# Two scalar-engine operations a trial in the threshold search of every tile, held-back sums, and later maxima in step 17

### What is the reference?

```python
B, S, D, H, DK, HI, DI, K = 2, 2048, 256, 16, 16, 4, 64, 128
def attn(x, w_qkv, w_o, w_qi, w_ki, w_wi):
    qkv = (x @ w_qkv.T).reshape(b, s, 3, H, DK)
    q, k, v = rope(qkv[:, :, 0]), rope(qkv[:, :, 1]), qkv[:, :, 2]
    qi = (x @ w_qi.T).reshape(b, s, HI, DI)
    ki, wi = x @ w_ki.T, x @ w_wi.T
    dots = einsum('bthd,bsd->bths', qi, ki)
    idx_scores = (relu(dots) * wi[:, :, :, None]).sum(axis=2)
    masked = where(causal, -inf, idx_scores)
    allow = the K = 128 largest of each row of masked
    scores = einsum('bthd,bshd->bhts', q, k) / sqrt(DK)
    attn = softmax(where(allow, scores, -inf))
    return einsum('bhts,bshd->bthd', attn, v).reshape(b, s, D) @ w_o.T
x = x + attn(layernorm(x))                 # float32 throughout
y = layernorm(x)
gf = sigmoid net of the mean of y over s   # 256-128-64-1, gelu
for _ in range(3):
    tf = sigmoid net of y                  # 256-256-128-64-1, gelu
    y = y + (0.1 + r * (0.7 * gf + 0.3 * tf - 0.5) * 2) * twist(y)
return x + (the last y)
```

### What does the change do?

All 30 tiles that are searched now use two ACT operations a trial: a Sign of the count, and an Identity that makes the next threshold from it with a slope and an offset. POOL works out slope and offset for the next trial from the sign alone and no longer waits for the threshold that ACT made. The slopes, halves, offsets and bases of the trials lie in tables of their own columns; the step sizes come with the table of ranks instead of memsets on POOL. A small outward margin is added to the last threshold. POOL's setting-up of a search has other operations in another order, with two fewer that wait for one another ahead of the first threshold. POOL's sums of dots are held back: a sum is done after four more trials, or when a third one falls due, or at the step's end. In step 17 the maxima begin after 0.35 of the later part of the step's list. The load of the residual input moves by one step of four.

```diff
@@ -50,9 +50,12 @@
 CYCLES = 3
 CHOOSE_US = 6 / 960
 EARLY = 3
+HOLD = 4
+GUARD = 2.0 ** -20
 DOTS_BY = 0.75
 PAIR_US = 1.6
 LATE_MAX = 0.6
+RELOAD_MAX = 0.35
 SOONER = 0.7
 
 
@@ -65,10 +68,18 @@
     return lay(np.repeat(cos, 2, axis=1)), lay(sin), lay(-sin)
 
 
+def step_sizes():
+
+
+    q = 0.25 ** np.arange(1.0, TRIALS + 2)
+    return np.append(q[:TRIALS], 2 * q[TRIALS])
+
+
 def rank_tables():
 
 
-    row = np.concatenate([-STEP * np.arange(P), -STEP * P * np.arange(NT), np.arange(RANKS) + 1.0, P * np.arange(1, NT + 1) - 2 * TOPK + 1])
+    row = np.concatenate([-STEP * np.arange(P), -STEP * P * np.arange(NT), np.arange(RANKS) + 1.0, P * np.arange(1, NT + 1) - 2 * TOPK + 1,
+                          step_sizes()])
     return np.ascontiguousarray(np.broadcast_to(row.astype(np.float32), (P, row.size)))
 
 
@@ -122,7 +133,7 @@
         if self.projects(u):
             out.append(("project", KD))
 
-        late = LATE_MAX if a and u == self.first_tile(u) else 0.0
+        late = (LATE_MAX if u == NT else RELOAD_MAX) if u in (NT, NT + 1) else 0.0
         rest = [(late + (1 - late) * (i + 0.5) / len(maxima), e) for i, e in enumerate(maxima)]
         rest += [((i + 0.3) / (len(pairs) - first), e) for i, e in enumerate(pairs[first:])]
         rest += [(DOTS_BY * (i + 0.4) / len(dots), e) for i, e in enumerate(dots)]
@@ -182,10 +193,6 @@
 
     def by_vector(self, u, j, p):
         return self.tail(u) and (2 * j + p) % 4 in ((1, 2, 3) if u >= NTB else (1, 3))
-
-    def foresees(self, u):
-
-        return self.tile(u) >= 11 or NT < u <= NT + GT
 
     def attend(self, u):
         return ((u - GT) // GT, (u - GT) % GT) if u >= GT else None
@@ -551,7 +558,8 @@
     qkD, qiD, vD, kiD, x2D = scratch
     identf, identb, hide, woT, tables = consts
     key_step, block_step, ranks = tables[:, 0:P], tables[:, P:P + NT], tables[:, P + NT:P + NT + RANKS]
-    minus_most = tables[:, P + NT + RANKS:]
+    minus_most = tables[:, P + NT + RANKS:P + NT + RANKS + NT]
+    step_table = tables[:, -TRIALS - 1:]
     st = Steps()
     with ExitStack() as ctx:
         sb = lambda n, s, d: ctx.enter_context(nc.sbuf_tensor(n, s, d))
...
@@ -635,8 +645,7 @@
         weighted = sem("weighted")
         cleared = sem("cleared")
         counted, ranged, pool_chain = sem("counted"), sem("ranged"), sem("pool_chain")
-        moved, foreseen, quarters_set = sem("moved"), sem("foreseen"), sem("quarters_set")
-        act_chain = sem("act_chain")
+        sided, moved, foreseen = sem("sided"), sem("moved"), sem("foreseen")
         consts_set, bad_done, long_way = sem("consts_set"), sem("bad_done"), sem("long_way")
         summed, causal_done, chain = sem("summed"), sem("causal_done"), sem("chain")
         bias_done, msplit_done, m_turned, mT_done = sem("bias_done"), sem("msplit_done"), sem("m_turned"), sem("mT_done")
@@ -668,7 +677,11 @@
 
         def foresights(u, k):
 
-            return TRIALS * (sum(1 for v in range(u + 1) if st.tile(v) and st.foresees(v)) - 1) + k
+            return 2 * (TRIALS * (nth(u) - 1) + k)
+
+        def turnings(u, k):
+
+            return TRIALS * (nth(u) - 1) + k
 
         def nth(u):
 
@@ -761,7 +774,7 @@
                         load_keys(1, u - NT - 1)
                     if u > GT and st.attend(u - 1)[1] == NQ - 1:
                         store(u - 1)
-                    if a and a[1] == 1:
+                    if a and a[1] == 2:
                         if a[0]:
                             sp.wait_ge(x2_out, 16 * a[0])
                         sp.dma_start(xg[:], xb[a[0] // NG, :, a[0] % NG * GT:(a[0] % NG + 1) * GT, :]).then_inc(x_in, 16)
@@ -908,8 +921,6 @@
                 dve.memset(one[:], 1.0).then_inc(consts_set, 1)
                 dve.memset(zero_bias[:], ZERO).then_inc(consts_set, 1)
                 dve.memset(nothing[:], 0.0).then_inc(consts_set, 1)
-                dve.wait_ge(consts_set, 3)
-                dve.memset(last_half[:], 0.5 ** (TRIALS + 1)).then_inc(consts_set, 1)
                 for e in st.dots(0) + st.dots(1):
                     weigh(*e)
                 for u in range(st.n):
@@ -959,53 +970,55 @@
                     ins.then_inc(pool_chain, 1)
                     pool.wait_ge(pool_chain, links[0])
 
+                def step(ins):
+
+                    links[0] += 1
+                    ins.then_inc(pool_chain, 1)
+
                 most = lambda n: 2 * TOPK - 2 - n
 
-                def set_range(u):
-
-                    n = st.width(u)
-                    pool.wait_ge(counted, COUNTS * (nth(u) - 1) + 3)
-                    link(pool.tensor_scalar(exceeds[:], sides[:, 0:2], most(n), None, ALU.is_gt))
-                    link(pool.tensor_tensor(terms[:, 0:1], exceeds[:, 0:1], exceeds[:, 1:2], ALU.subtract))
-                    link(pool.tensor_scalar(curve[:, 1:2], terms[:, 0:1], (n + 1 / 3) * STEP, None, ALU.mult))
-                    link(pool.tensor_tensor(terms[:, 1:2], exceeds[:, 0:1], exceeds[:, 1:2], ALU.add))
-                    link(pool.tensor_scalar(terms[:, 2:3], sides[:, 2:3], -SPREAD / min(n - P, MEAN_OF), None, ALU.mult))
-                    link(pool.tensor_scalar(curve[:, 0:1], terms[:, 1:2], -1.0, terms[:, 2:3], ALU.add, ALU.mult))
-                    pool.tensor_scalar(v[:, 0:1], exceeds[:, 0:1], 0.5, None, ALU.subtract).then_inc(ranged, 1)
-
-                def set_slope(u):
+                def set_slopes(u):
 
                     n = st.width(u)
                     gap = (n + 1 / 3) * STEP
                     pool.wait_ge(counted, COUNTS * (nth(u) - 1) + 3)
+                    step(pool.tensor_scalar(spread[:], sides[:, 2:3], -SPREAD / min(n - P, MEAN_OF), None, ALU.mult))
                     link(pool.tensor_scalar(exceeds[:], sides[:, 0:2], most(n), None, ALU.is_gt))
+                    step(pool.tensor_tensor(terms[:, 0:1], exceeds[:, 0:1], exceeds[:, 1:2], ALU.subtract))
                     link(pool.tensor_tensor(terms[:, 1:2], exceeds[:, 0:1], exceeds[:, 1:2], ALU.add))
-                    link(pool.tensor_scalar(terms[:, 2:3], sides[:, 2:3], -SPREAD / min(n - P, MEAN_OF), None, ALU.mult))
-                    link(pool.tensor_scalar(terms[:, 3:4], terms[:, 1:2], -1.0, terms[:, 2:3], ALU.add, ALU.mult))
-                    link(pool.tensor_scalar(bends[:], quarters[:], terms[:, 3:4], None, ALU.mult))
-                    link(pool.tensor_tensor(terms[:, 0:1], exceeds[:, 0:1], exceeds[:, 1:2], ALU.subtract))
-                    pool.tensor_scalar(minus_t[:], terms[:, 0:1], -0.5 * gap, bends[:, 0:1], ALU.mult, ALU.add).then_inc(ranged, 1)
+                    step(pool.tensor_scalar(jump[:, 0:1], terms[:, 0:1], -0.5 * gap, None, ALU.mult))
+                    link(pool.tensor_scalar(bend[:], terms[:, 1:2], -1.0, spread[:, 0:1], ALU.add, ALU.mult))
+                    pool.tensor_scalar(minus_t[:], bend[:], 0.25, jump[:, 0:1], ALU.mult, ALU.add).then_inc(ranged, 1)
+                    step(pool.tensor_scalar(bends[:], step_table, bend[:, 0:1], None, ALU.mult))
+                    step(pool.tensor_scalar(jump[:, 1:2], terms[:, 0:1], 0.25 * gap, None, ALU.mult))
+                    link(pool.tensor_scalar(middle[:], terms[:, 1:2], -1.0, None, ALU.add))
                     pool.wait_ge(ranged, nth(u))
-                    link(pool.tensor_tensor(ahead[:], minus_t[:], bends[:, 1:2], ALU.add))
-                    link(pool.tensor_scalar(scaled[:], terms[:, 0:1], 0.25 * gap, None, ALU.mult))
-                    link(pool.tensor_scalar(terms[:, 1:2], terms[:, 1:2], -1.0, None, ALU.add))
-                    link(pool.tensor_scalar(slope[:], bends[:, 0:1], terms[:, 1:2], scaled[:, 0:1], ALU.mult, ALU.add))
-                    pool.tensor_scalar(half_slope[:], slope[:], 0.5, None, ALU.mult).then_inc(foreseen, 1)
+                    step(pool.tensor_scalar(outward[:], bend[:], middle[:, 0:1], GUARD, ALU.mult, ALU.mult))
+                    pool.tensor_scalar(slopes[:, 1:2], bends[:, 0:1], middle[:, 0:1], jump[:, 1:2], ALU.mult, ALU.add).then_inc(foreseen, 1)
+                    pool.tensor_tensor(aheads[:, 1:2], minus_t[:], bends[:, 1:2], ALU.add).then_inc(foreseen, 1)
+                    look_on(u, 1)
+
+                def look_on(u, k):
+
+                    pool.wait_ge(foreseen, foresights(u, k))
+                    if k < TRIALS - 1:
+                        step(pool.tensor_scalar(halves[:, k:k + 1], slopes[:, k:k + 1], 0.5, None, ALU.mult))
+                        step(pool.tensor_tensor(bases[:, k:k + 1], aheads[:, k:k + 1], bends[:, k + 1:k + 2], ALU.add))
+                    elif k == TRIALS - 1:
+                        step(pool.tensor_tensor(guarded[:], aheads[:, k:k + 1], outward[:], ALU.add))
+                        step(pool.tensor_tensor(last_slope[:], slopes[:, k:k + 1], bends[:, k:k + 1], ALU.add))
+                        link(pool.tensor_scalar(halves[:, k:k + 1], slopes[:, k:k + 1], 0.5, bends[:, TRIALS:], ALU.mult, ALU.add))
```

(97 more changed lines are left out.)

### What did one profiled run look like?

How to read it: one execution, slowest core, us unless ns; L and a number is a source line. 1 busy time by engine, 2 the same in 40 slices (tenths; PEclk the granted TensorE clock), 3 DMA queues, 4 the chain that set the end, 5 groups by cost and what they waited for, 6 DMA issues and landing times. The chain is left out here.

```text
span 2189.0 us, 28650 instructions
## 1 busy us (share of the span) xinstructions
PE 1744.0 (80%) x8844; PEld 651.6 (30%) x8844; DVE 1580.2 (72%) x3338; ACT 1450.5 (66%) x2602; POOL 717.9 (33%) x1098
## 2 busy tenths in 40 slices
PE   7994457877788888886887778787888889958995
PEld 4552112232223222231223223222322232224332
DVE  6662567878897888955776887888678868755555
ACT  3441888878776868475887888875678738835441
POOL 5663334433553451032443443355444000000000
PEclk9997559789998999998998879998999999988997
DMA  3538421000000000013235001000000000021002
GB/s 113 174 120 159 75 29 36 10 21 20 10 10 21 18 28 10 3 28 49 40 39 112 11 19 32 11 10 9 22 1 1 1 13 9 1 61 37 0 1 77
DMA packets 81738, 78.90 MB, mean 36 GB/s; under 512 B 10368, under 2 KB 77568, under 8 KB 81456
## 3 DMA queue, kind: packets, MB, share of 16 engines
q1 hardware_dynamic: 81584, 77.05, 15.3%
HBM read 47.87 MB, written 28.57 MB: 35 GB/s over the span
## 5 line engine op out<-in xcount | busy, mean ns | idle before, releaser
L861 DVE CUSTOM_DVE_ANT_0 work<-ring,work 128x1024 bf16<-128x1024 f32 (+7 forms) x768 | 669.7, 908 | 146.7 <-PE ring L1280 143.6
L1062 ACT ACTIVATE prob<-ring 128x1024 f32<-128x1024 f32 (+3 forms) x552 | 475.7, 884 | 279.4 <-PE ring L1206 275.0
L1204 PE MATMUL ring<-Q,K 99*128 99x512 bf16 (+3 forms) x1280 | 428.0, 365 | 79.5 <-ACT prob L1062 25.5
L1280 PE MATMUL ring<-K,Q 96*128 96x512 bf16 (+3 forms) x1264 | 363.8, 378 | 122.5 <-DVE mx L861 54.6
L1023 POOL TENSOR_TENSOR sc<-sc,relu 128x512 f32<-128x512 f32 (+3 forms) x234 | 271.1, 1158 | 323.4 <-DVE relu L850 187.9
L1206 PE MATMUL ring<-maskT,hide 128*128 128x512 fp8e4 x960 | 340.6, 363 | 0.0
L1148 ACT ACTIVATE unread<-sc,small 128x256 fp8e4<-128x256 f32 (+14 forms) x240 | 301.1, 1255 | 13.4 <-POOL small L987 6.0
L1223 PE MATMUL pO<-prob,V 128*32 128x512 f32 (+3 forms) x2208 | 267.7, 559 | 17.2 <-ACT prob L1062 14.7
L1280 PEld LDWEIGHTS ring<-K,Q 96*128 96x128 bf16 x1264 | 91.7, 100 | 456.4 <-DVE mx L861 192.3
L1193 PE MATMUL ring<-kiT,qi_t 64*128 64x512 f32 (+3 forms) x624 | 178.6, 653 | 59.4 <-DMA qi_t<-qi_scratch 34.3
L1204 PEld LDWEIGHTS ring<-Q,K 99*128 99x128 bf16 x1280 | 123.0, 101 | 339.7 <-ACT prob L1062 103.3
(11 more groups left out here) (185 smaller groups left out, 2357.7 us busy)
## 6 DMA issues: line engine op xcount, KB each, us to landing
qk_parts<-stage SPq DMA_DIRECT2D x16, 768.0 KB, 7.4
K<-qk_parts SPq DMA_DIRECT2D x48, 256.0 KB, 10.2
Q<-qk_parts SPq DMA_DIRECT2D x192, 64.0 KB, 2.4
xn<-x_dram SPq DMA_DIRECT2D x8, 512.0 KB, 7.0
qi_scratch<-qi SPq DMA_DIRECT2D x8, 512.0 KB, 3.1
xg<-x_dram SPq DMA_DIRECT2D x8, 512.0 KB, 4.2
x_scratch<-xg SPq DMA_DIRECT2D x8, 512.0 KB, 3.0
x<-x_scratch SPq DMA_DIRECT2D x8, 512.0 KB, 5.4
```

What stands on the lines that cost most here:

```text
L861: dve.tensor_tensor_reduce(out=junk[:, c % 2, 0:w], in0=view(key, w), in1=bias[:, k * PW:k * PW + w], scale=1.0, scalar=-3.0e38, op0=ALU.a ...
L1062: act.activation(prob_at(u, j, p)[:, :, c0:GW], ring[slot][:, :, c0:GW], ACT.Exp, scale=float(DK) ** -0.5).then_inc(taken["exp"], 1)
L1204: mm = pe.matmul(r[:, a, c0:GW], keys(g, h, j * P, P), Q99[g % 2][:, h, c0:GW], start=True, stop=later)
L1280: mm = pe.matmul(r[:, c // 512, 0:cw], Q99[g % 2][0:KR, h, t * P:(t + 1) * P], (first_keys[:, h, :] if u == NT else keys(g, h, k * PW + c, ...
```

### How fast was the old version?

| what | before |
|---|---|
| measured time, median of 3 | 2183.75 us |
| profiled execution: its own time / its span | 2190.8 us / 2189.0 us |
| busy PE | 1744.0 us (80%) |
| busy DVE | 1580.2 us (72%) |
| busy ACT | 1450.5 us (66%) |
| busy POOL | 717.9 us (33%) |

### Faster or slower?

Change in run time: +1.2%.

The kernel after the change takes 2211.85 us (median of four runs, 2208.06 to 2216.14), against 2185.65 us for the kernel before in the same rounds: the ratio is 1.012, with a 95% interval of 1.0103 to 1.0137. It is slower by about 26 us. The prediction was 2154 us, with a range up to 2180 us.

What follows compares the result with a forecast made beforehand. The prediction took ACT to pace the kernel where the change acts, with DVE 2 to 7% behind. Its terms, 40 - 12 + 5 + 5 - 8, made about 30 us saved, giving 2154 us, range 2130 to 2180 us.

Steps and rivals of the forecast that it cites:

- The saving itself: In each old four-operation trial on ACT: 1.40 us between two counts becomes about 0.74 us, 0.66 less.
- the estimate of 100 us: ACT's time saved over 16 tiles by the shorter trials: 6.3 us a tile, about 100 us.
- 40 us of the saving: In the tiles where ACT leads, about 40 us of ACT's saving moves the end; nothing for the others.
- POOL's new waits: ACT waiting for POOL's slopes in 16 more tiles: near zero, at worst 20 us; 8 us in the sum.
- DVE's price: Held sums keep the relu buffers longer, costing DVE 10 to 15 us; 12 us in the sum.
- The other side that was named: In 28 steps with dots, held sums block DVE and PE's ring, 1.5 us more each: 2195 us; slower had chance 0.10.
- Start of a search: A shorter start of each search gives back some 5 us of 24.9 us.
- Step 17: Later maxima recover 5 us of the 14.2 us that PE waits there for the reloaded keys.

### Why was the prediction wrong?

**Main cause.** In 16 of 30 tiles the search's trials, the passes of ACT that count the scores above a threshold, began to need a slope and an offset from POOL ahead of each new threshold. POOL does its work in the order of its list, and in front there often stand the sums of index scores, 1.3 us each and up to 5 us in a row. Giving those 16 tiles their four operations on ACT back, with all else as after the change, took the kernel from 2211.85 to 2185.45 us, although ACT then had 85.6 us more to do. Turning the 16 tiles to two operations alone, by the code that existed before, took it from 2183.34 to 2248.02 us, with 158.9 us of ACT's waiting for slopes instead of 32.6.

How the loss divides between the sums in front and POOL's own operations was not measured: with no sum held back, sums ran for 93.2 of the 159.7 us that ACT waited for offsets, and 0.65 us more of POOL's work in each of 210 trials, with the sums as they were, added 71 us to the kernel after.

**The saving itself was read rightly.** A trial was forecast at 0.74 us ahead of its count instead of 1.40. In the trace after, the sign starts at 1253.63 and the count at 1254.36, so it is 0.73 us. ACT's busy time fell by 82.6 us; the estimate of 100 us also has the gaps between the operations in it.

**The step that failed: that 40 us of the saving reach the end while POOL's new waits cost next to nothing (8 us in the sum, 20 at worst).** The first half took the busy share of ACT (304 of 390 us) for its claim on the end. It holds only if the shorter chain needs nothing new, and no run shows what the shorter chain gives where it does not wait for POOL. The second half took the 32.1 us of waits in 14 tiles, expected about as much from 16 others, and cut both to a third for the held sums. With two operations in all tiles and nothing held back, the 16 tiles alone waited 134.0 us, four times the figure, and their steps grew by some 60 us.

Narrow tiles are not the reason by themselves: tiles 1 to 4 of the second batch, which are among the 14, waited 4.9 us in that run, and tiles 1 to 4 of the first batch, of the same widths, 32.4 us. The former are searched in steps of 49 to 67 us, the latter in steps of 23 to 30 us (steps 1 to 3), so trials and sums follow one another more closely there. That this is what decides is a reading which no run tested. Also, a wait of ACT is not the whole price, since exponentials stand behind the trial in ACT's order. They free slots of the ring, the buffers into which PE writes its scores, and DVE feeds on that ring. In the step that searches tile 23, one wait of ACT of 4.34 us was followed by 3.08 us on PE and 2.64 us on DVE.

**Holding sums back: DVE's price came out as forecast, its other side was not seen as a trade.** The forecast put 10 to 15 us on the relu buffers, without a row behind it. Holding back alone, on the kernel before, cost 13.9 us (9.6 to 19.7 by its interval), so the agreement is in part luck. With trials of all tiles on POOL, holding back is a gain instead, of 14 to 17 us (2225.52 us without it, 2211.85 us with it), as it cuts ACT's waits for offsets from 156.5 to 44.5 us. It moves delay from ACT to DVE (29.4 us waiting for sums) and to the next search's first pass (57.8 instead of 34.6 us). The forecast had let the hold bring ACT's waits down and had still kept the full gain of 40 us.

**The other side that was named** (held sums block DVE and PE, 2195 us) had a real mechanism at less than the price of the loss. The dependence on POOL in both directions, ACT for offsets and DVE for sums, was the one to name.

**Start of a search: near in the waits.** 5 us were forecast. ACT's waits there went from 30.9 us (24.9 and 6.0, two kinds of tile) to 26.6 us, 4.3 us less. By the diff, three of POOL's operations fewer (not two) wait there for the one before them. What that is worth at the end was not tried.

**Step 17: right in direction, too small.** 5 us were forecast of 14.2 us of PE's waiting. The later maxima, with the later load of the residual input, gave 12.3 us alone, and step 17 went from 66.7 to 50.1 us.

The parts nearly add up: -12.3 (step 17), +13.9 (hold), +26.4 (16 tiles through POOL) make +28.0 us, and +26.2 us were measured. The new code of POOL in the 14 tiles and the margin on the last threshold have what is left, which is within the spread of the runs; neither was run by itself.

### What carries over to other kernels?

Before a chain on a busy engine is shortened with help from another engine, look at what else stands in the helper's queue and how long a run of it is. Two helper operations of 0.34 us behind 5 us of sums can cost more than the operations that they save, and a low busy share of the helper (33% here) says nothing about that. The waits of tiles that use the hand-over already are a poor measure for others: look at how closely hand-overs and long items follow one another in the steps to be changed. To restrict such a hand-over to the steps where it does not wait is what these runs suggest; only the return to the kernel's old choice of tiles was measured. A rule that orders the helper's work, like holding back, should be judged together with the dependence that it serves: here it cost 14 us without it and was worth 14 to 17 us with it.

### What did the runs show of the hardware that was not expected?

**Small DVE operations stretch beside POOL's sums.** Around the start of step 22 after the change, the timeline shows DVE and then POOL:

```profile
1239.15 1.19 DVE L898 TENSOR_TENSOR mrem<-mrem,msplit 128x16 f32<-128x16 f32 x1
1240.37 0.17 DVE L897 CAST msplit<-mrem 128x16 bf16<-128x16 f32 x1
1240.58 1.12 DVE L898 TENSOR_TENSOR mrem<-mrem,msplit 128x16 f32<-128x16 f32 x1
...
1242.01 1.05 DVE L825 TENSOR_SCALAR is_rank<-tables,small 128x15 f32<-128x15 f32 x1
```

```profile
1239.04 2.62 POOL L1036 TENSOR_TENSOR sc<-sc,relu 128x512 f32<-128x512 f32 x2 [0.17 <-POOL sc L1036]
1241.75 1.28 POOL L1042 TENSOR_TENSOR sc<-sc,tables 128x512 f32<-128x512 f32 x1
1243.11 1.97 POOL L1043 TENSOR_TENSOR sc<-sc,tables 128x512 f32<-128x512 f32 x1
```

The median of L898 is 0.176 us, yet here it takes 1.19 and 1.12 us and ends about when one POOL operation does; L825 takes 1.05 instead of 0.23 us; and POOL's L1043, beside a DVE operation of two inputs from 1243.09 on, takes 1.97 instead of 1.04 us. Sums held to the step's end now meet the serial part of DVE's step. DVE's busy time over the span rose by 12.8 us (1580.2 to 1593.0). It is 1583.1 us with nothing held back and 1581.7 us with the 16 tiles on four operations, so it takes both parts of the change together. The Trainium skill, page "SBUF — State Buffer", section "SBUF: two separate sides", says that VectorE and GpSimd share a pair of ports as an exclusive lock, which the one that starts first keeps for its whole instruction, and that a VectorE operation with two SBUF inputs (against a GpSimd operation that reads SBUF), or in a 2-port mode, needs it. By that rule L898 and L826 (the two-input operation from 1243.09 on) would block, and be blocked, as they are; the trace agrees, with 1.19 against 0.176 us. For L825, which has one tensor as input, the rule would need a 2-port mode, which the trace does not show.

**PE's clock fell in the step where PE waited.** The windows of PE alone in step 22 after the change (length, busy time, clock, DMA share, GB/s):

```profile
1260.00:1265.00 5.00, 3.46 (x18) 1.00 0.00 0
1265.00:1270.00 5.00, 3.79 (x12) 0.59 0.00 0
1270.00:1275.00 5.00, 3.23 (x16) 0.50 0.25 72
```

The granted clock is 1.00 (2.4 GHz) to 1265 and 0.50 (1.2 GHz) from 1270 on, after a stretch in which PE was busy 3.5 to 4.1 us in five. So it fell ahead of ACT's wait of 4.34 us, which begins at 1270.86. Over the step it is 0.76, against 0.86 before, and PE's 134 matmuls take 27.71 instead of 25.65 us. So a part of this step's growth of 6.2 us is PE running slower. Over the whole kernel the 8844 matmuls took 1744.0 us before, 1750.0 us after and 1788.8 us with POOL's trial made longer (granted clock 0.904, 0.900 and 0.874). The clock is lower in the kernels that wait more; which of the two brings the other about, no run here separates.
